# Second expert layer: W1 cut as 128 rows plus 64 rows in two row halves, bias after the turn, weights loaded in portions

**Profiler page.** How to read it: one execution, slowest core, us unless ns; L and a number is a source line. 1 busy time by engine, 2 the same in 40 slices (tenths; PEclk the granted TensorE clock), 3 DMA queues, 4 the chain that set the end, 5 groups by cost and what they waited for, 6 DMA issues and landing times. The chain is left out here.

```text
span 801.7 us, 13721 instructions
## 1 busy us (share of the span) xinstructions
PE 649.0 (81%) x4550; PEld 483.4 (60%) x4550; DVE 393.9 (49%) x985; ACT 256.1 (32%) x574; POOL 178.4 (22%) x192
## 2 busy tenths in 40 slices
PE   6699996949988999999647214583599999999992
PEld 6689996937844555555323103472387787778772
DVE  0256662158646665646648884587322222222220
ACT  0133333226620111111157943541133333333330
POOL 3012121030011000000052630000334544444432
PEclk9799997559969999999955555555699999999997
DMA  9732322154001000000000436952112222222213
GB/s 288 139 108 81 93 59 30 60 109 52 2 0 30 0 1 2 0 1 0 0 1 0 44 33 142 309 169 71 37 21 41 38 35 41 41 34 39 41 21 94
DMA packets 84032, 46.24 MB, mean 58 GB/s; under 512 B 59389, under 2 KB 77582, under 8 KB 83942
## 3 DMA queue, kind: packets, MB, share of 16 engines
q1 hardware_dynamic: 70578, 32.96, 17.0%
q0 software_dynamic: 10048, 10.23, 7.7%
q10 hardware_dynamic: 3348, 2.28, 1.2%
HBM read 34.24 MB, written 12.75 MB: 59 GB/s over the span
## 5 line engine op out<-in xcount | busy, mean ns | idle before, releaser
L1710 PE MATMUL bank<-qks,big 96*128 (+1 forms) x312 | 110.1, 495 | 0.9 <-ACT big L1779 0.6
L1820 POOL DMA_INDIRECT sums_of<-xn,token_i x39 | 61.8, 1584 | 113.4 <-ACT xn L1797 108.0
L1733 PE MATMUL bank<-weights,big 128*128 x468 | 82.6, 326 | 0.8 <-ACT big L1790 0.8
L1016 DVE SCALAR_TENSOR_TENSOR h<-bank,comb,h 128x192 f32<-128x192 f32 x144 | 50.2, 410 | 58.9 <-PE bank L932 58.9
L1710 PEld LDWEIGHTS bank<-qks,big 96*128 96x128 f32 (+1 forms) x312 | 57.1, 193 | 34.0 <-issue 3.4
L1733 PEld LDWEIGHTS bank<-weights,big 128*128 128x128 f32 x468 | 75.1, 190 | 1.3 <-issue 1.0
L919 PE MATMUL bank<-xnT,weights 128*128 128x512 f32 x144 | 69.9, 608 | 0.5 <-PEq L621 0.5
L932 PEld LDWEIGHTS bank<-weights,qks 128*128 128x128 f32 x288 | 47.0, 193 | 30.9 <-issue 16.3
L1608 DVE TENSOR_SCALAR big<-bank 128x384 f32<-128x384 f32 x39 | 21.7, 558 | 87.7 <-PE bank L1710 87.7
L960 ACT ACTIVATE qks<-bank 128x512 f32<-128x512 f32 x36 | 21.5, 598 | 133.7 <-PE bank L923 129.9
L932 PE MATMUL bank<-weights,qks 128*128 128x192 f32 x288 | 57.7, 345 | 4.5 <-DVE qks L1007 3.9
(11 more groups left out here) (287 smaller groups left out, 1131.4 us busy)
## 6 DMA issues: line engine op xcount, KB each, us to landing
xload<-in_x SPq DMA_DIRECT2D x16, 384.0 KB, 3.1
qks<-in_L_ffn_W SPq DMA_DIRECT2D x8, 576.0 KB
weights<-in_L_ffn_W SPq DMA_DIRECT2D x8, 576.0 KB, 10.8
big<-in_L_tok_proj_weight SPq DMA_DIRECT2D x4, 576.0 KB, 8.2
v_scratch<-vt POOLq DMA_DIRECT2D x32, 48.0 KB, 2.1
pos_scratch<-big SPq DMA_DIRECT2D x8, 192.0 KB, 1.9
xload<-pos_scratch SPq DMA_DIRECT2D x8, 192.0 KB, 2.7
sums_of<-h SPq DMA_DIRECT2D x4, 384.0 KB, 3.2
```

What stands on the lines that cost most here:

```text
L1016: nc.vector.scalar_tensor_tensor(tile, bank[6 + k // 2][:, (k % 2) * E:(k % 2 + 1) * E], comb[:, ds(blk * TPB + k, 1), e:e + 1].rearrange( ...
L1710: mm = nc.tensor.matmul(bank[half][:, 0:FH], xsT[0:rows, u, c, :], w1_all[0:rows, ds(expert, 1), c, half * FH:(half + 1) * FH] .rearrange( ...
L1733: mm = nc.tensor.matmul(bank[6 + u][:, 0:E], hiddenT[:, u, c * P:(c + 1) * P], w2_all[:, ds(expert, 1), c, :].rearrange("p a n -> p (a n)" ...
L1820: pool.indirect_dma_start(out=sums_of, out_offset=bass.IndirectOffsetOnAxis(ap=token_i[:, t:t + 1], axis=0), in_=xn[:, t % 2, :], in_offse ...
```

**Old kernel.**

| what | before |
|---|---|
| median of 3 runs (800.72 to 802.29) | 802.24 us |
| the profiled execution, its own time | 803.51 us |
| its span in the trace | 801.7 us |
| TensorE matmul busy | 649.0 us (81%) |
| VectorE busy | 393.9 us (49%) |
| ScalarE busy | 256.1 us (32%) |
| GpSimd busy | 178.4 us (22%) |
| granted TensorE clock, 460 to 560 us | 0.50 |
| granted TensorE clock, 560 to 580 us | 0.57 |
| granted TensorE clock, 580 to 780 us | 1.00 |
| TensorE busy, 600 to 780 us | 180.0 of 180 us |

**Computes.**

```python
def _L1_ffn_ref(x, Wr, W1, b1, W2, b2):          # x: 2048 tokens x 192; W1: 8 x 192 x 768; W2: 8 x 768 x 192
    gate_logits = x_flat @ Wr
    topw, topi = jax.lax.top_k(gate_logits, 2)
    topw = jax.nn.softmax(topw, axis=-1)
    combine = jnp.zeros((T, 8), dtype=x.dtype).at[jnp.arange(T)[:, None], topi].add(topw)
    h = jax.nn.relu(jnp.einsum('td,edh->eth', x_flat, W1) + b1[:, None, :])
    y = jnp.einsum('eth,ehd->etd', h, W2) + b2[:, None, :]
    out = jnp.einsum('te,etd->td', combine, y)
...
h = h + _L1_attn_ref(_layernorm(h), ...)
h = h + _L1_ffn_ref(_layernorm(h), Wr, W1, b1, W2, b2)
```

**Change tried.** W1 is kept as 128 rows (`w1_main`) and 64 rows (`w1_rest`: the first half of the columns on partitions 0 to 63, the second on 64 to 127). `up` runs two matmuls over 128 rows and then two over 64 rows, on the two row halves. The 64 rows are first copied to a fixed place by VectorE (`stage_rest`). Token rows in memory become 264 floats (128, the last 64 twice, 8 weights) in place of 200. b1 and the relu move behind the turn, in pieces of 128 columns. The value stage turns a pair before it attends to the one ahead; the square root's table is touched at that stage's end; the weights come in portions at other times; matmuls with unused results (`warm`) stand ahead of the expert loop.

```diff
@@ value stage @@
-                unrolled(PAIRS, [(attend, 2), (turn, 1)])
+                unrolled(PAIRS, [(turn, 1), (attend, 2)])
...
+                nc.scalar.activation(sdev[:, 0:1], eps[:, 0:1], ACT.Sqrt)
@@ expert loop, VectorE @@
+                def stage_rest(t):
+                    expert = expert_of(dve, t)
+                    wait(dve, up9, 2 * t - 2)
+                    nc.vector.tensor_copy(rest_now[:, t % 2, :],
+                                          w1_rest[:, ds(expert, 1), :].rearrange("p a f -> p (a f)")).then_inc(wr9, 1)
+                def hold(t):
+                    dve.wait_ge(up9, 2 * t + 2)
+                    wait(dve, turn9, 2 * t - 2)
+                    nc.vector.tensor_copy(hidden[:, t % 2, FH:FF], bank[1][:, 0:FH]).then_inc(hd9, 1)
                 def relu(t):
-                    nc.vector.tensor_scalar(hidden[:, u, FH:FF], bank[1][:, 0:FH], 0.0, None, ALU.max)\
-                        .then_inc(rd9, 1)
-                def keep(t):
                     dve.wait_ge(turn9, 2 * t + 2)
                     wait(dve, y9, t - 1)
-                    nc.vector.tensor_copy(hiddenT[:, t % 2, FH:FF], bank[3][:, 0:FH]).then_inc(td9, 1)
+                    for c in range(FC // 2):
+                        nc.vector.tensor_scalar(
+                            hiddenT[:, u, FH + c * P:FH + (c + 1) * P], bank[3][:, c * P:(c + 1) * P],
+                            b1c[:, ds(expert, 1), FC // 2 + c:FC // 2 + c + 1].rearrange("p a c -> p (a c)"), 0.0,
+                            ALU.add, ALU.max).then_inc(rd9, 1)
...
-                unrolled(SLOT_TILES, [(output, 4), (keep, 3), (relu, 2)])
+                unrolled(SLOT_TILES, [(output, 4), (relu, 3), (hold, 2), (stage_rest, 1)])
@@ expert loop, TensorE @@
+                def warm(n):
+                    for _ in range(n):
+                        nc.tensor.matmul(bank[0][:, :].rearrange("p (a b) -> p a b", a=4), ones16[:, :],
+                                         ones16[:, :].unsqueeze(1).broadcast_to([P, 4, P]), start=True, stop=True)
...
+                warm(WARM)            # 14
                 pe.wait_ge(columns, 1)
...
+                warm(WARM_LATE)       # 12
...
                 def up(t):
                     pe.wait_ge(xt9, t + 1)
-                    for half in range(2):
-                        wait(pe, (ra9, rd9)[half], t)
-                        for c in range(2):
-                            rows = EH + c
-                            mm = nc.tensor.matmul(
-                                bank[half][:, 0:FH], xsT[0:rows, u, c, :],
-                                w1_all[0:rows, ds(expert, 1), c, half * FH:(half + 1) * FH]
-                                .rearrange("p a f -> p (a f)"), start=(c == 0), stop=(c == 1))
-                        mm.then_inc(up9, 1)
+                    pe.wait_ge(wr9, t + 1)
+                    for r in range(2):
+                        wait(pe, (ha9, hd9)[r], t)
+                        nc.tensor.matmul(bank[r][:, 0:FH], xsT[:, u, 0, :],
+                                         w1_main[:, ds(expert, 1), r * FH:(r + 1) * FH].rearrange("p a f -> p (a f)"),
+                                         start=True, stop=False)
+                    for r in range(2):
+                        rows = slice(REST1 * r, REST1 * (r + 1))
+                        nc.tensor.matmul(bank[r][:, 0:FH], xsT[rows, u, 1, :], rest_now[rows, u, :],
+                                         start=False, stop=True).then_inc(up9, 1)
@@ expert loop, ScalarE: hold and relu as on VectorE, for the first half @@
...
@@ loads: W1 in four portions of two experts, two in the value stage, two in the projection stage; W2 behind them @@
-                load_w2(sp, range(NE1))
                 for q in range(NT // GROUP):
+                    if q < 2:
+                        load_w1(sp, 2 + q)
+                    else:
+                        load_w2(sp, range(4 * q - 8, 4 * q - 4))
...
                     sp.dma_start(x_rows[rows, 0:E].rearrange(tile_rows, p=P), rows_x[:, tiles, :]).then_inc(x_stored, 16)
+                    sp.dma_start(x_rows[rows, E:2 * P].rearrange(tile_rows, p=P), rows_x[:, tiles, P:E])\
+                        .then_inc(x_stored, 16)
```

More of the change, by code:

```diff
@@ L240, in tower @@
         wround = big[0:EH, 12 * E:18 * E].rearrange("p (c n) -> p c n", c=2)
-        w1_all = qks[0:EH + 1, :].rearrange("p (e c f) -> p e c f", e=NE1, c=2)
+        w1_main = qks[:, 0:NE1 * FF].rearrange("p (e f) -> p e f", e=NE1)
+        w1_rest = qks[:, NE1 * FF:NE1 * 3 * FF // 2].rearrange("p (e f) -> p e f", e=NE1)
+        rest_now = qks[:, NE1 * 3 * FF // 2:NE1 * 3 * FF // 2 + FF].rearrange("p (u f) -> p u f", u=2)
+        b1c = sb("b1c", [P, NE1, FC])
         w2_all = weights[:, 0:NE1 * FC * E].rearrange("p (e c n) -> p e c n", e=NE1, c=FC)
@@ L248, in tower @@
         XS = 8
-        xs = xnT[:, 0:XS * (E + NE1)].rearrange("p (u e) -> p u e", u=XS)
-        xsT = big[0:EH + 1, 4 * FF + 2 * E:4 * FF + 2 * E + 4 * P].rearrange("p (u c t) -> p u c t", u=2, c=2)
+        xs = xnT[:, 0:XS * (2 * P + NE1)].rearrange("p (u e) -> p u e", u=XS)
+        xsT = big[:, 4 * FF + 2 * E:4 * FF + 2 * E + 4 * P].rearrange("p (u c t) -> p u c t", u=2, c=2)
         onto_line = xnT[:, 0:T].bitcast(BF16).rearrange("p (n j) -> p n j", n=2 * NT)
@@ L264, in tower @@
         pos_scr = nc.dram_tensor("pos_scratch", [IMAGES, S, E], F32, kind="Internal").ap()
-        x_rows = nc.dram_tensor("x_rows", [T + P, E + NE1], F32, kind="Internal").ap()
+        x_rows = nc.dram_tensor("x_rows", [T + P, 2 * P + NE1], F32, kind="Internal").ap()
         sums_of = nc.dram_tensor("sums_of", [T + P, E], F32, kind="Internal").ap()
@@ L866, in tower @@
         EXP = NE0 + 1
-        wq1_loaded, amw, prw, ln3 = (sem(n) for n in ("wq1_loaded", "amw", "prw", "ln3"))
+        wq1_loaded, b1_loaded, amw, prw, ln3 = (sem(n) for n in ("wq1_loaded", "b1_loaded", "amw", "prw", "ln3"))
         sdev3, inv3, am3, pr3, sc3, scw = (sem(n) for n in ("sdev3", "inv3", "am3", "pr3", "sc3", "scw"))
@@ L897, in _ @@
                 sp.dma_start(wproj32, a["L1_attn_w_proj"]).then_inc(wq1_loaded, 16)
+                for e in range(NE1):
+                    sp.dma_start(b1c[:, e, :], a["L1_ffn_b1"][0, e, :].rearrange("(c p) -> p c", p=P),
+                                 allow_slow_non_contiguous=True).then_inc(b1_loaded, 16)
             @block.gpsimd
@@ L1089, in tower, with load_w1 @@
         w1_loaded, w2_loaded = sem("w1_loaded"), sem("w2_loaded")
+        FH = FF // 2
+        REST1 = E - P
+        W1_PARTS, PER_PART = 4, NE1 // 4
+        W1_LOADS = 4 * W1_PARTS
+        def load_w1(eng, q):
+            some = slice(q * PER_PART, (q + 1) * PER_PART)
+            w1_in = a["L1_ffn_W1"].rearrange("e r f -> r e f")
+            rest = w1_in[EH - REST1:EH, some, FF:2 * FF]
+            for dest, src in ((w1_main[0:EH, some, :], w1_in[:, some, 0:FF]),
+                              (w1_main[EH:P, some, :], w1_in[0:P - EH, some, FF:2 * FF]),
+                              (w1_rest[0:REST1, some, :], rest[:, :, 0:FH]), (w1_rest[REST1:P, some, :], rest[:, :, FH:FF])):
+                eng.dma_start(dest, src).then_inc(w1_loaded, 16)
         def load_w2(eng, experts):
@@ L1373, in _ @@
                     load_v16(sp, n)
[L1374 to L1377, removed]
+                for q in range(2):
+                    sp.wait_ge(o_ps6, 3 * q + 1)
+                    load_w1(sp, q)
             @block.vector
@@ L1466, in tower @@
         xs_loaded = [sem(f"xs_loaded{u}") for u in range(XS)]
-        ones_row, tr9, xt9, up9, ra9, rd9, turn9, ta9, td9, y9, yb9, yw9, y_added, stored = (sem(n) for n in (
-            "ones_row", "tr9", "xt9", "up9", "ra9", "rd9", "turn9", "ta9", "td9", "y9", "yb9", "yw9", "y_added",
-            "stored"))
+        tr9, xt9, wr9, up9, ha9, hd9, turn9, ra9, rd9, y9, yb9, yw9, y_added, stored = (sem(n) for n in (
+            "tr9", "xt9", "wr9", "up9", "ha9", "hd9", "turn9", "ra9", "rd9", "y9", "yb9", "yw9", "y_added", "stored"))
         b2_loaded = sem("b2_loaded")
         b2r = xload[:, :, :].rearrange("p u k -> p (u k)").rearrange("p (e n) -> p e n", e=NE1)
-        FH = FF // 2
         CHUNK = 8
-        X_STORES, SUM_STORES = NT // GROUP + 3, NT // GROUP + 1
+        WARM, WARM_LATE = 14, 12
+        X_STORES, SUM_STORES = 2 * (NT // GROUP) + 4, NT // GROUP + 1
         def expert_of(eng, t):
@@ L1602, in _ @@
                 nc.vector.tensor_copy(token_i[:, :], table[:, 1, :]).then_inc(table_known, 1)
+                def stage_rest(t):
[7 more added lines that the diff above has]
+                    nc.vector.tensor_copy(hidden[:, t % 2, FH:FF], bank[1][:, 0:FH]).then_inc(hd9, 1)
                 def relu(t):
                     u = t % 2
-                    dve.wait_ge(up9, 2 * t + 2)
-                    wait(dve, turn9, 2 * t - 2)
-                    nc.vector.tensor_scalar(hidden[:, u, FH:FF], bank[1][:, 0:FH], 0.0, None, ALU.max)\
```

(69 more changed lines are left out.)

**Forecast.** The prediction took TensorE to bound the kernel from about 580 us. Its savings, 21 (`up`) + 4 (value stage) + 1 (table load) + 2 (warming) = 28, perhaps 32 us, gave 773 us, range 766 to 783 us.

**Outcome.** Change in run time: -2.7%.

The changed kernel took 780.70 us (median of 4 runs, 780.12 to 782.83) against 802.26 us for the kernel before on the same chip: a ratio of 0.9729, 95% interval 0.9690 to 0.9768, or 21.6 us less. The profiled execution took 780.36 us, with a span of 778.2 us, 23.5 us under the span of before.

The account below looks back on a forecast made before the run.

Parts of the forecast that it names:

- `up` falls to about 2.05 us. That is 0.54 us a tile: Expert loop: two full matmuls plus a 64-row pair cut `up` from 2.59 us, saving 21 us over 39 tiles.
- the ratio of an earlier expert layer: Expert loop: a 64-row pair costs about 0.58 of two matmuls, 0.75 us here, from that layer's 1.13 and 1.45 us.
- hiding most of 0.73 us of idle time in each of eight pairs: Value stage: turning a pair ahead hides most of TensorE's idle time between turn and attend, about 4 us.
- The small terms: Ahead of and at the loop's start: early table load about 1 us, warming perhaps 2 us.
- The early load of the square root's table: Ahead of the expert loop: loading the table early should save about 1 us.
- The matmuls that warm: Start of the expert loop: the first `up` took 5.48 us at the low clock; warming may recover 2 us.
- The forecast that the scatters: Expert loop: scatters follow one another no faster than 4.25 us, under the new period of about 4.85 us.
- The strongest way to the other side: Expert loop: pair does not overlap, `up` keeps 2.6 us, waits add 0.3 us a tile; about 806 us; slower: chance 0.03.

**Why the prediction was right in direction and range, and where its terms were off.**

The forecast was 773 us, between 766 and 783; the measured 780.70 us lies near the top. Two terms were off and partly cancelled, and that the time fell inside the range is in part luck: 3.8 us of the gain came from a stop of TensorE that the forecast had not seen. Had that stop stayed, the kernel would have taken about 784.5 us (an estimate, 780.70 + 3.8), outside the range.

The expert loop. The forecast took the step `up` of a tile (the multiplication by W1) from 2.59 to 2.05 us, sizing the pair of 64-row matmuls at 0.58 of two full ones, 0.75 us, and so counted 0.54 us a tile, 21 us over 39 tiles. The pair took 0.85 us, and the step behind it, which the forecast left as it was, grew from 0.22 to 0.37 us. The period fell from 5.42 to 5.11 us, 0.30 us a tile, about 12 us in all. The step that failed is "`up` falls to about 2.05 us. That is 0.54 us a tile": the mechanism was right and the term was mis-sized. It carried the ratio of an earlier expert layer over as if all of it scaled with the columns, and had no term for the way back to 128 rows. The trace of the kernel before already showed such a surplus. In that layer the pair starts at 362.29 us, and these lines follow:

```profile
363.35 1.57 PE L932 MATMUL bank<-weights,qks 128*128 128x192 f32 x8
...
365.19 0.19 PEld L919 LDWEIGHTS bank<-xnT,weights 128*128 128x128 f32 x1 [0.24 <-issue]
365.62 0.19 PEld L919 LDWEIGHTS bank<-xnT,weights 128*128 128x128 f32 x1 [0.24 <-issue]
```

From start to start the pair took 1.06 us. Each float32 matmul leaves two records. Those over 128 rows followed one another every 0.43 us (their loads at 365.19 and 365.62), so half of four of them is 0.86 us: a surplus of 0.20 us at 512 columns, the same as in the loop at 384. The forecast divided busy times instead, 1.13 and 1.45 us, which hid that this part is fixed. With the pair issued twice in the changed kernel (804.01 us, one run) the second pair added only 0.64 us, so the overlap is full and the surplus of 0.20 + 0.15 us a tile belongs to the two switches between 128 and 64 rows: the weight load there starts only with its matmul, after 0.55 us of idle time, while loads between matmuls of 128 rows run ahead, and in the kernel before also the one from 97 to 128 rows (0.32 us ahead). The Trainium skill, "TensorE: Matmul & The Clock Gate", Part 3 on packing small matmuls, says that weight loads overlap with running matmuls only where the row groups differ. The idle 0.55 us at the switches fits that, but the traces do not bear the sentence out as it stands: loads among the 128-row matmuls, on the same row groups, run ahead here as well. The Trainium skill, Part 2 of "TensorE: Matmul & The Clock Gate", section "Step-by-step: what each phase is for", has a second case in which a load is pulled ahead, namely when it targets the background weight buffer. Why the loads at the switches do not run ahead is not shown.

The value stage. The forecast counted 4 us from hiding most of 0.73 us of idle time in each of eight pairs. The stretch shrank by 10.2 us. 6.4 us is the order itself: the period of a pair fell from 2.15 to 1.35 us. The other 3.8 us is a stop of TensorE in the middle of the seventh attend, marked as issue (it waited for nothing that the profile shows), that the forecast did not see, because it read the steady period and not the stage's end: in the trace of before its last attend ends at 503.47 us and not before 500. With the loads of W1 held back, in the kernel before (802.37 us), the stop was gone; with the old order put back into the changed kernel (787.24 us) it returned, 2.96 us long; with the new order alone it was gone too, and that kernel took 792.65 us, 0.9848 of the kernel before. So the order did it, not the portions. That the stop is a wait for instructions is argued from the mark and from where one packet of the instruction queue falls. In both traces with the stop it lies inside the stop, and TensorE goes on 1.3 to 1.5 us after the window that holds it (from 499.6 to 501.05 us, and from 498.4 to 499.73 us). In the traces without the stop it comes ahead of the seventh attend: from 494.4 to 495.4 us (attend at 497.87) with the loads held back, from 489.7 to 490.9 us (attend at 492.60) with the new order alone. This fits every trace, but no run moved that packet alone, so it is not shown. It would also be why the new order escapes: the packet comes while W1's loads have only just begun (issued from 489.09 us, DMA share 0.60 from 489 to 490 us), where in the kernel before it comes ten microseconds after them (issued from 488.01 us), with the share at 0.99 or more since 489 us.

The small terms held. The early load of the square root's table was to save 1 us: the stretch that holds it shrank by 1.4 us, though no run moved the table alone. The matmuls that warm were to recover 2 us: without them (782.58 us) the trace lost 2.2 us up to the third tile, though the timed ratios (0.9725 and 0.9729) don't separate the two kernels.

The forecast that the scatters (GpSimd's adding of a tile's rows into memory), which it took to follow one another no faster than every 4.25 us, stay under the period held: GpSimd waits for weighed rows ahead of 37 of the 39 scatters, as before, and the period is 5.11 us. At the end of the changed kernel two follow one another after 4.17 us (763.12 to 767.29). The strongest way to the other side, a pair that does not overlap, did not come; forced, by putting both matmuls on the same row half, the kernel took 804.30 us (one run), where the kernel before took 804.95 us beside it: the loop then cost as much more as the rest of the change saved.

So the measured outcome has two causes of about equal size: turning a pair ahead in the value stage, 10.2 us by the trace and a ratio of 0.9848 alone, and the overlap of two row halves in the expert loop, about 12 us by the period, without which the kernel stood at 804.30 us, level with the kernel before. The smaller parts of the 23.5 us in the trace are warming (2.2 us) and the stretch with the table load (1.4 us), less 1.1 us ahead of the value stage and 0.9 us at the loop's end.

**What to carry to other kernels.**

Two matmuls over 64 rows on the two row halves cost what one over 128 rows does (0.64 us for the second pair, 0.65 us for a full matmul), but each switch between 128 and 64 rows exposes a weight load; here the two switches of a tile take 0.35 us of the 0.65 us that the overlap saves. So count the switches, and put as many packed matmuls as there are between two of them. When a short run of matmuls is to be carried over to another width, read it from start to start up to the instruction behind it: that shows the fixed part. And read a short unrolled stage to its end: its steady period showed 0.7 us a pair, while a stop of 3.8 us stood in one pair alone.

**What was not expected of the hardware.**

TensorE can stop in the middle of a run of unrolled matmuls while weights fill the DMA engines: with the old order 3.79 us with W1 in one go, 2.96 us with W1 in portions, none with nothing else in transfer. Full engines alone do not make it stop: with the new order there was no stop, with the DMA share at 1.02 to 1.06 from 492 to 494 us. The Trainium skill, "Runtime: NRT & Kernel Launch", section on instruction fetch mechanics, says that each engine's instructions come in blocks of 16 KiB over a DMA queue of the engine's own and that crossing a block is mostly hidden. The packet of 0.02 MB in the instruction queue agrees with such a block; the 3.79 us is a case in which, if the stop is such a fetch, it was not hidden.
